# One VectorE multiply over two neighbouring PSUM slots in the scan of a fused four-layer network

## The chip, the cores and the metric

The kernel is one program on one core of a Trainium2 chip. The metric is the device time of one execution in microseconds (us); several executions are timed and their median is used. The engines are named as the profile names them: PE (TensorE, matrix multiply), DVE (VectorE), ACT (ScalarE), POOL (GpSimd), and SP, which issues most of the transfers (DMA).

## The reference, cut to what matters

The reference is a network of four layers on a batch of 16 images of 96 channels and 56x56 pixels: a masked convolution block, a block with a selective state-space scan, and two Fourier-mixing blocks with small feed-forward nets. The change touches only the scan. For each image, each of four scan orders and each of 192 channels there are 16 states, and every state is a first-order recurrence along the 3136 pixels:

```
h[n, t] = exp(dt[t] * A[n]) * h[n, t-1] + u[t] * B[n, t]      n = 0..15
y[t]    = sum over n of C[n, t] * h[n, t]
```

`u` (the input times dt) and `dt` differ by channel, `B` and `C` are shared by the channels.

## The kernel before

The program runs phases one after the other; between two phases all engines meet. `scan_phase` (L1212) is the longest. Its work is 48 blocks of 128 rows (3 for each of the 16 images; the loop variable is `k`), each scanned in two directions `d`. A direction has 3136 pixels in NSC = 4 pieces of SC = 784, and 16 states, so S = 64 steps (piece c, state n), which are taken four at a time: G = 16 groups `g` for a direction and PG = 32 groups for a `k`. `by_groups` unrolls the 32 groups of one `k` for every engine; the first `k` is written out and the other 47 run in a loop.

The four steps of a group have roles, in this order: FIRST, BY_POOL, SECOND, THIRD. Each step needs the row B[n] replicated over the 128 partitions, the product u*B, the decay exp(dt*A), the scan itself, the product with C, and the sum into y:

- PE replicates B with two bf16 matmuls (512 and 272 columns) into a slot of PSUM (`replicate_b`, L1359), and adds up the products with C into `psY` with fp32 matmuls (`add_up`, L1372).
- `psB` is `[128, 3, 1024]` fp32: three slots of two banks each, of which 784 columns are used. Which slot a step uses comes from `slot(g, role)`: with turn t in 0, 1, 2, FIRST is in slot t, SECOND in t+1, BY_POOL in t+2, THIRD again in t (all modulo 3). The turns are `[g % 3 for g in range(31)] + [2]`: over 32 groups turn 0 comes 11 times, turn 1 ten times, turn 2 eleven times, the last group (g = 31) among them.
- ACT writes the decays (`decay`, L1419), to SBUF (`da`) or, for BY_POOL, to PSUM; it copies the BY_POOL row of B to SBUF (`copy_b`, L1407), where POOL multiplies it by u (L1507).
- DVE multiplies the other three rows by u in place in PSUM (`times_b`, L1465) and does all four scans (`scan`, L1484), in the order FIRST product, SECOND product, scan FIRST, scan BY_POOL, THIRD product, scan SECOND, scan THIRD.
- POOL multiplies every h with C (`times_c`, L1515).
- SP loads dt, u and the rows of B and C.

The engines are tied by counting semaphores. PE raises `b_ready` once for each replicated row: BY_POOL, FIRST, SECOND, THIRD. DVE raises `db_ready` once for each of its products and `h_ready` once for each scan. A scan of the roles FIRST, SECOND and THIRD waits for `da_ready`, `hc_ready`, `db_ready` up to its own product, and, in the pieces c > 0, `h_ready` of 16 steps before. PE waits for `h_ready` before it overwrites a slot: in an ordinary group the slot of FIRST is free after scan SECOND of the group before, and the same wait frees SECOND's. In the last group of each `k` (g = 31) the turn is 2 behind a group of turn 0, and there the slot in which the BY_POOL row is replicated is that of the last scan of the group before.

Of the kernel before, what the change touches and what calls it, by code (L numbers as in the profile page):

```python
# [11 lines left out]
ALU = mybir.AluOpType  # L12
# [11 lines left out]
NS = 16  # L24
# [5 lines left out]
SC = L // 4  # L30
# [9 lines left out]
def after(q):  # L40

    return q + 1 + AHEAD


def room(q, depth):

    return q + 1 + AHEAD - depth


def landed(n, dmas=1):  # L50

    return 16 * dmas * (n + 1)
# [1159 lines left out]
def scan_phase(nc, B, dt_dram, u_dram, b_dram, bc_dram, a_dram, sel_dram, w, y_dram):  # L1212


    with Phase(nc, "scan") as p:
        dt = [p.sb(f"dt{s}", [128, L]) for s in range(2)]
        u = [p.sb(f"u{s}", [128, L]) for s in range(2)]
# [11 lines left out]
        psB = p.ps("psB", [128, 3, 1024])  # L1229
# [4 lines left out]
        b_ready = p.sem("b_ready")  # L1234
# [3 lines left out]
        db_ready = p.sem("db_ready")  # L1238
# [12 lines left out]
        G = S // 4  # L1251
        PG = 2 * G
        FIRST, BY_POOL, SECOND, THIRD = range(4)
        turn_of = [g % 3 for g in range(PG - 1)] + [2]

        def slot(g, role):

            return (turn_of[g % PG] + {FIRST: 0, BY_POOL: 2, SECOND: 1, THIRD: 0}[role]) % 3
# [13 lines left out]
        def multiplied(k, d, g, role):  # L1272

            return 3 * ((2 * k + d) * G + g) + {FIRST: 0, SECOND: 1, THIRD: 2}[role]

        def copied(k, d, g):

            return (2 * k + d) * G + g

        def by_groups(eng, group, lag):  # L1280


            def turn(k):
                for d in range(2):
                    for g in range(G):
                        def earlier(step, back, d=d, g=g):
                            i = 4 * g - back
                            if i >= 0:
                                step(k, d, i)
                            elif d == 1:  # L1290
                                step(k, 0, S + i)
                            elif not isinstance(k, int):
                                step(k - 1, 1, S + i)
                        group(k, d, g, earlier)
            turn(0)
            with eng.Fori(1, T) as k:
                turn(k)
            for step in lag:
                step(T - 1, 1)
        block = p.block()  # L1300

        def span(d, c):

            return SC * (c if d == 0 else NSC - 1 - c)
# [150 lines left out]
        @block.vector  # L1455
        def _(dve):
            dve.sem_inc(db_ready, AHEAD)
            dve.sem_inc(h_ready, AHEAD)

            def times_b(k, d, g, role):  # L1460
                i = 4 * g + role
                t0 = span(d, i // NS)
                dve.wait_ge(b_ready, after(4 * copied(k, d, g) + {FIRST: 1, SECOND: 2, THIRD: 3}[role]))
                db = psB[:, slot(d * G + g, role), 0:SC]
                dve.tensor_tensor(db, u[d][:, t0:t0 + SC], db, ALU.mult).then_inc(db_ready, 1)  # L1465

            def scan(k, d, g, role):
                i = 4 * g + role
                c, n, q = i // NS, i % NS, (2 * k + d) * S + i
                dve.wait_ge(da_ready, after(q))  # L1470
                dve.wait_ge(hc_ready, room(q, NS))
                ps = psB[:, slot(d * G + g, role), 0:SC]
                if role == BY_POOL:
                    dve.wait_ge(dbsb_ready, after(copied(k, d, g)))
                    decay, db = ps, bsb
                else:
                    m = multiplied(k, d, g, role)
                    dve.wait_ge(db_ready, after(m))
                    decay, db = da[:, (3 * g + {FIRST: 0, SECOND: 1, THIRD: 2}[role]) % 2], ps
                way = slice(None, None, -1) if d else slice(None)  # L1480
                last = 0 if d else SC - 1
                if c > 0:
                    dve.wait_ge(h_ready, room(q, NS))
                dve.tensor_tensor_scan(h[:, n, way], decay[:, way], db[:, way],  # L1484
                                       0.0 if c == 0 else h[:, n, last:last + 1], ALU.mult, ALU.add).then_inc(h_ready, 1)

            def group(k, d, g, earlier):
                if g == 0:
                    dve.wait_ge(loaded[d], landed(k, LOADS))
                times_b(k, d, g, FIRST)  # L1490
                times_b(k, d, g, SECOND)
                scan(k, d, g, FIRST)
                scan(k, d, g, BY_POOL)
                times_b(k, d, g, THIRD)
                scan(k, d, g, SECOND)
                scan(k, d, g, THIRD)
            by_groups(dve, group, [])

        @block.gpsimd
# [1098 lines left out]
```

## Time and profile before

| | |
|---|---|
| Median of 3 executions | 27301.1 us (27282.5 to 27319.03) |
| The profiled execution | 27321.28 us, its span 27319.5 us |
| DVE busy over the span | 22328.0 us (82%) |
| PE busy | 21075.0 us (77%) |
| POOL busy | 15249.4 us (56%) |
| ACT busy | 12969.2 us (47%) |
| Granted TensorE clock, mean | 0.939 of full speed |

The profile is one execution, so sums of durations are to be set against 27321 us. "Busy" counts each record's length; on DVE two neighbouring records can overlap, the next beginning before the one before has ended, so a sum of lengths can be more than the time that passes. Where two instructions follow each other without a pause, the time that one costs is the distance from its start to the next start. In a timeline, neighbouring records of one kind are merged, "x2" with the length from the first start to the last end.

### The profile page before, as it was taken

Reading aid. Unit: us, or ns where it says so; the run is one execution under the profiler, and the core shown is the slowest. Engines: PE = TensorE matmul, PEld = TensorE weight load, DVE = VectorE, ACT = ScalarE, POOL = GpSimd, SP = SyncE. Lnnn points to the kernel's source line nnn. Section 1 sums busy time; section 2 is a strip of 40 time slices with the busy share of each in tenths; the row PEclk is TensorE's granted clock in tenths of the full one; section 3 lists DMA queues with packets and bytes.
Section 4 is the critical chain, followed back from the end, with each engine's and each line's share of the span. In section 5 each row is a group of like instructions: output and inputs, shape, how many; then the busy total and the mean of one; then the engine's idle time right before and its main releaser. Section 6 shows DMA issues by size and latency. Waiting matters only on the chain. (4 is left out here: it accounts for less than half of the span.)

```text
span 27319.5 us, 288429 instructions
## 1 busy us (share of the span) xinstructions
PE 21075.0 (77%) x72027; PEld 10581.8 (39%) x72027; DVE 22328.0 (82%) x22077; ACT 12969.2 (47%) x16503; POOL 15249.4 (56%) x8804
## 2 busy tenths in 40 slices
PE   6888899776777777777777777777777368978888
PEld 2333344222333333333333333333333123575575
DVE  7778620888999999999999999999999763475676
ACT  1222331986444444444444444444444245555556
POOL 1222100002999999999999999999999420002003
PEclk9999999888999999999999999999999789987988
DMA  1000264777888888888888888888888893345435
GB/s 40 15 11 15 66 130 96 229 238 221 199 196 199 197 200 199 196 200 197 199 199 195 200 197 199 199 195 199 198 198 200 221 242 85 99 94 82 113 80 87
DMA packets 1999824, 4320.32 MB, mean 158 GB/s; under 512 B 654263, under 2 KB 927447, under 8 KB 1945722
## 3 DMA queue, kind: packets, MB, share of 16 engines
q1 hardware_dynamic: 1962586, 4162.02, 67.2%
q10 hardware_dynamic: 36096, 147.74, 1.6%
q14 instruction: 994, 8.14, 0.1%
q8 instruction: 148, 2.42, 0.0%
HBM read 3507.55 MB, written 801.75 MB: 158 GB/s over the span
## 5 line engine op out<-in xcount | busy, mean ns | idle before, releaser
L1515 POOL TENSOR_TENSOR scan_c_then_hc<-scan_h,scan_c_then_hc 128x784 f32<-128x784 f32 x6144 | 11210.8, 1848 | 623.5 <-DVE scan_h L1484 617.8
L1372 PE MATMUL scan_psY<-scan_c_then_hc,scan_ident 128*128 128x512 f32 (+1 forms) x24576 | 8950.2, 496 | 5.4 <-ACT scan_y L1429 4.7
L1419 ACT ACTIVATE scan_da<-scan_dt,scan_at 128x784 f32<-128x784 f32 x4608 | 4345.9, 943 | 3982.0 <-DVE scan_h L1484 3982.0
L1484 DVE TENSOR_TENSOR_SCAN scan_h<-scan_da,scan_h,scan_psB 128x784 f32<-128x784 f32 x3456 | 6231.3, 1830 | 0.0
L1359 PE MATMUL scan_psB<-scan_brow,scan_sel 96*128 96x512 bf16 (+1 forms) x12288 | 2876.6, 337 | 3816.5 <-DVE scan_h L1484 3742.7
L1372 PEld LDWEIGHTS scan_psY<-scan_c_then_hc,scan_ident 128*128 128x128 f32 x24576 | 4376.6, 192 | 3682.2 <-issue 3020.4
L1507 POOL TENSOR_TENSOR scan_b_then_db<-scan_u,scan_b_then_db 128x784 f32<-128x784 f32 x1536 | 2847.8, 1854 | 3903.1 <-ACT scan_b_then_db L1407 3748.5
L1465 DVE TENSOR_TENSOR scan_psB<-scan_u,scan_psB 128x784 f32<-128x784 f32 x4608 | 4281.2, 958 | 273.1 <-PE scan_psB L1359 216.2
L1359 PEld LDWEIGHTS scan_psB<-scan_brow,scan_sel 96*128 96x128 bf16 x12288 | 840.3, 98 | 5843.6 <-DVE scan_h L1484 5522.7
L646 DVE SCALAR_TENSOR_TENSOR l_psD<-l_grid,l_wdw,l_psD 128x896 f32<-128x896 f32 (+1 forms) x1920 | 1985.0, 1039 | 582.6 <-PE l_psD L451 525.6
L2370 POOL TENSOR_TENSOR output_tiny<-output_bq 128x1 f32<-128x1 f32 x224 | 95.0, 424 | 4216.7 <-DVE output_h L2422 4216.7
L1407 ACT ACTIVATE scan_b_then_db<-scan_psB 128x784 f32<-128x784 f32 x1536 | 1264.6, 823 | 2481.1 <-PE scan_psB L1359 2481.1
L1484 DVE TENSOR_TENSOR_SCAN scan_h<-scan_psB,scan_h,scan_b_then_db 128x784 f32<-128x784 f32 x1152 | 2097.9, 1821 | 0.0
L1484 DVE TENSOR_TENSOR_SCAN scan_h<-scan_da,scan_psB 128x784 f32<-128x784 f32 x1152 | 2008.1, 1770 | 0.0
L535 POOL TENSOR_TENSOR l_grid<-l_up,l_dil 128x448 f32<-128x448 f32 (+1 forms) x560 | 626.7, 1125 | 2445.1 <-ACT l_up L493 2238.7
L1419 ACT ACTIVATE scan_psB<-scan_dt,scan_at 128x784 f32<-128x784 f32 x1536 | 1409.8, 918 | 1131.3 <-DVE scan_h L1484 1131.3
L451 PE MATMUL l_psD<-l_grid,l_diag 128*128 128x448 f32 x3360 | 1510.9, 588 | 229.1 <-ACT l_h L514 224.8
L1053 PE MATMUL dt_psT<-dt_raw,dt_wdt 128*128 128x448 f32 x1344 | 757.4, 714 | 463.1 <-ACT dt_raw L1073 463.0
L451 PEld LDWEIGHTS l_psD<-l_grid,l_diag 128*128 128x128 f32 x3360 | 657.8, 204 | 1040.8 <-issue 767.3
L873 PE MATMUL conv_ps<-conv_x,conv_band 112*112 112x424 f32 (+3 forms) x2688 | 982.6, 528 | 31.6 <-DMA conv_band<-dw_pad 31.6
L514 ACT ACTIVATE l_h<-l_psD,l_cur 128x896 f32<-128x896 f32 (+1 forms) x320 | 320.8, 1002 | 1287.7 <-DVE l_psD L646 1286.5
L855 DVE MEMSET conv_pad<- 1x1 f32 x96 | 5.7, 59 | 944.6 <-ACT conv_o L888 943.5
(247 smaller groups left out, 25945.6 us busy)
## 6 DMA issues: line engine op xcount, KB each, us to landing
scan_c_then_hc<-bc_rows SPq DMA_DIRECT2D x3072, 784.0 KB, 9.0
scan_dt<-dt SPq DMA_DIRECT2D x384, 392.0 KB
scan_u<-u SPq DMA_DIRECT2D x384, 392.0 KB
dt<-dt_dt SPq DMA_DIRECT2D x96, 896.0 KB, 4.0
u<-dt_u SPq DMA_DIRECT2D x96, 896.0 KB, 5.9
spectrum_y<-first_step SPq DMA_DIRECT2D x64, 1218.0 KB
y<-scan_y ACTq DMA_DIRECT2D x192, 392.0 KB, 8.3
scan_brow<-b_rows SPq DMA_DIRECT2D x384, 147.0 KB
```

Of the source, the lines that this page charges most:

```text
L451: mm = pe.matmul(psD[:, c % 4, :, 0:W], diag[:, t, k], grid[:, (t + s * NT) % 2, r0:r0 + 8, k % 3:k % 3 + W], start=k == 0, stop=k == TAPS ...
L646: v.scalar_tensor_tensor(a, grid[:, (t + s * NT) % 2, r0:r0 + 8 * nc_, k % 3:k % 3 + W], wdw[:, t, k:k + 1], a, ALU.mult, ALU.add).then_in ...
L873: mm = pe.matmul(out[:, :, lo:lo + n_], band[s][:, k], x[s][:, bs, lo + d:lo + d + n_], start=j == 0, stop=j == KSZ - 1)
L1053: mm = pe.matmul(psT[:, m % 2, t, 0:CH], wdt[:, m // NCH, t], raw[:, r, half], start=True, stop=True)
L1359: mm = pe.matmul(psB[:, out, lo:hi], sel[d][:, n, :], brow[d][:, t0 + lo:t0 + hi], start=True, stop=True)
L1372: mm = pe.matmul(psY[:, lo:hi], ident[:], hc[:, i % CR, lo:hi], start=n == 0 and d == 0, stop=n == NS - 1)
L1407: act.activation(bsb[:], psB[:, slot(d * G + g, SECOND), 0:SC], ACT.Copy).then_inc(bsb_ready, 1)
L1419: act.activation(out, dt[d][:, t0:t0 + SC], ACT.Exp, bias=0.0, scale=at[d][:, n:n + 1]).then_inc(da_ready, 1)
L1465: dve.tensor_tensor(db, u[d][:, t0:t0 + SC], db, ALU.mult).then_inc(db_ready, 1)
L1484: dve.tensor_tensor_scan(h[:, n, way], decay[:, way], db[:, way], 0.0 if c == 0 else h[:, n, last:last + 1], ALU.mult, ALU.add).then_inc(h ...
L1507: pool.tensor_tensor(bsb[:], u[d][:, t0:t0 + SC], bsb[:], ALU.mult).then_inc(dbsb_ready, 1)
L1515: pool.tensor_tensor(c, h[:, n], c, ALU.mult).then_inc(hc_ready, 1)
```

## The change

FIRST's and SECOND's products are made by one function. It waits once, for the third replicated row of the group (SECOND's). Where SECOND's slot is the one right behind FIRST's (turns 0 and 1), one DVE instruction multiplies both slots: its in and out operand is `psB[:, s1:s1 + 2, 0:SC]` (2 x 784 columns, 240 columns skipped between them), and u is read twice through a broadcast. It raises `db_ready` by 2. Where the slots are 2 and 0 (turn 2), the two products remain two instructions, behind the one wait. THIRD's product, the scans and the other engines are as before.

```diff
-            def times_b(k, d, g, role):
-                i = 4 * g + role
-                t0 = span(d, i // NS)
-                dve.wait_ge(b_ready, after(4 * copied(k, d, g) + {FIRST: 1, SECOND: 2, THIRD: 3}[role]))
-                db = psB[:, slot(d * G + g, role), 0:SC]
+            def first_and_second_times_b(k, d, g):
+                t0 = span(d, 4 * g // NS)
+                dve.wait_ge(b_ready, after(4 * copied(k, d, g) + 2))
+                s1, s2 = slot(d * G + g, FIRST), slot(d * G + g, SECOND)
+                if s2 != s1 + 1:
+                    for out in (s1, s2):
+                        db = psB[:, out, 0:SC]
+                        dve.tensor_tensor(db, u[d][:, t0:t0 + SC], db, ALU.mult).then_inc(db_ready, 1)
+                    return
+                db = psB[:, s1:s1 + 2, 0:SC]
+                both = u[d][:, t0:t0 + SC].rearrange("p (o l) -> p o l", o=1).to_broadcast([128, 2, SC])
+                dve.tensor_tensor(db, both, db, ALU.mult).then_inc(db_ready, 2)
+
+            def third_times_b(k, d, g):
+                t0 = span(d, 4 * g // NS)
+                dve.wait_ge(b_ready, after(4 * copied(k, d, g) + 3))
+                db = psB[:, slot(d * G + g, THIRD), 0:SC]
                 dve.tensor_tensor(db, u[d][:, t0:t0 + SC], db, ALU.mult).then_inc(db_ready, 1)
...
             def group(k, d, g, earlier):
                 if g == 0:
                     dve.wait_ge(loaded[d], landed(k, LOADS))
-                times_b(k, d, g, FIRST)
-                times_b(k, d, g, SECOND)
+                first_and_second_times_b(k, d, g)
                 scan(k, d, g, FIRST)
                 scan(k, d, g, BY_POOL)
-                times_b(k, d, g, THIRD)
+                third_times_b(k, d, g)
                 scan(k, d, g, SECOND)
                 scan(k, d, g, THIRD)
```

## Rows read from the trace of the kernel before

**Rows 1.** The page: busy tenths of DVE and POOL in 40 slices.

```profile
DVE  7778620888999999999999999999999763475676
POOL 1222100002999999999999999999999420002003
```

**Rows 2.** The page: groups of the scan (count, busy us, mean ns, idle before).

```profile
L1515 POOL TENSOR_TENSOR scan_c_then_hc<-scan_h,scan_c_then_hc 128x784 f32<-128x784 f32 x6144 | 11210.8, 1848 | 623.5 <-DVE scan_h L1484 617.8
...
L1484 DVE TENSOR_TENSOR_SCAN scan_h<-scan_da,scan_h,scan_psB 128x784 f32<-128x784 f32 x3456 | 6231.3, 1830 | 0.0
...
L1507 POOL TENSOR_TENSOR scan_b_then_db<-scan_u,scan_b_then_db 128x784 f32<-128x784 f32 x1536 | 2847.8, 1854 | 3903.1 <-ACT scan_b_then_db L1407 3748.5
L1465 DVE TENSOR_TENSOR scan_psB<-scan_u,scan_psB 128x784 f32<-128x784 f32 x4608 | 4281.2, 958 | 273.1 <-PE scan_psB L1359 216.2
```

**Rows 3.** Busy time by stretch, in the scan (x: instructions).

```profile
core 0: us, PE busy (x) PEld busy (x) DVE busy (x) ACT busy (x) POOL busy (x), PEclk, DMA share, GB/s
12000.00:12096.00 96.00, 72.41 (x248) 34.69 (x247) 96.00 (x72) 48.25 (x55) 91.62 (x52) 1.00 0.90 194
```

**Rows 4.** Timeline of DVE, one ordinary group (start us, length us).

```profile
12281.12 1.83 DVE L1465 TENSOR_TENSOR scan_psB<-scan_u,scan_psB 128x784 f32<-128x784 f32 x2
12282.87 1.84 DVE L1484 TENSOR_TENSOR_SCAN scan_h<-scan_da,scan_h,scan_psB 128x784 f32<-128x784 f32 x1
12284.62 1.82 DVE L1484 TENSOR_TENSOR_SCAN scan_h<-scan_psB,scan_h,scan_b_then_db 128x784 f32<-128x784 f32 x1
12286.36 0.95 DVE L1465 TENSOR_TENSOR scan_psB<-scan_u,scan_psB 128x784 f32<-128x784 f32 x1
12287.23 3.57 DVE L1484 TENSOR_TENSOR_SCAN scan_h<-scan_da,scan_h,scan_psB 128x784 f32<-128x784 f32 x2
12290.72 1.83 DVE L1465 TENSOR_TENSOR scan_psB<-scan_u,scan_psB 128x784 f32<-128x784 f32 x2
```

**Rows 5.** L1465 alone (ns min/median/max).

```profile
L1465 DVE TENSOR_TENSOR scan_psB<-scan_u,scan_psB x4608: 947/955/980, 6614.9 to 21520.1; 128x784 f32<-128x784 f32 x192
```

**Rows 6.** Timeline of DVE in the dt phase: a 1568-column multiply.

```profile
5916.41 1.78 DVE L1178 TENSOR_TENSOR dt_b_packed<-dt_b_packed,dt_b_pieces 128x1568 f32<-128x1568 f32 x1
5918.11 0.62 DVE L1172 TENSOR_TENSOR dt_u<-dt_dt,dt_x 128x448 f32<-128x448 f32 x1
```

**Rows 7.** Timeline of DVE in layer 0: L632 waits for L630's result, the next L630 doesn't.

```profile
750.67 0.62 DVE L630 TENSOR_TENSOR l_out<-l_out,l_mask 96x448 f32<-96x448 f32 x1
751.32 0.62 DVE L632 TENSOR_TENSOR l_out<-l_out,l_x 96x448 f32<-96x448 f32 x1
751.86 0.62 DVE L630 TENSOR_TENSOR l_out<-l_out,l_mask 96x448 f32<-96x448 f32 x1
```

**Rows 8.** Layer 0: six taps in PSUM, each waiting for the one before; forms of L646.

```profile
689.00 1.16 DVE L646 SCALAR_TENSOR_TENSOR l_psD<-l_grid,l_wdw,l_psD 128x896 f32<-128x896 f32 x1
690.07 0.68 DVE L609 TENSOR_SCALAR l_mask<-l_psM,l_bmask 128x448 bf16<-128x448 f32 x1
...
1015.59 7.11 DVE L646 SCALAR_TENSOR_TENSOR l_psD<-l_grid,l_wdw,l_psD 128x896 f32<-128x896 f32 x6
1022.61 0.68 DVE L609 TENSOR_SCALAR l_mask<-l_psM,l_bmask 128x448 bf16<-128x448 f32 x1
...
L646 DVE SCALAR_TENSOR_TENSOR l_psD<-l_grid,l_wdw,l_psD 128x896 f32<-128x896 f32 x1440 | 1657.8, 1155 | 568.5 <-PE l_psD L451 525.6
L646 DVE SCALAR_TENSOR_TENSOR l_psD<-l_grid,l_wdw,l_psD 128x448 f32<-128x448 f32 x480 | 330.5, 688 | 14.1
```

**Rows 9.** Layer 0: a dependent instruction behind more than one wait.

```profile
1060.38 0.68 DVE L609 TENSOR_SCALAR l_mask<-l_psM,l_bmask 128x448 bf16<-128x448 f32 x1
1061.30 2.19 DVE L617 TENSOR_TENSOR l_wide<-l_mask 128x3248 bf16<-128x3248 bf16 x1 [0.24 <-DVE l_mask L609]
```

**Rows 10.** Groups with a broadcast input (L590) and with a transposed input (L1589).

```profile
L590 DVE TENSOR_TENSOR l_affg<-l_gcol,l_aff 128x80 f32<-128x80 f32 x4 | 1.0, 241 | 0.1
...
L1589 DVE TENSOR_TENSOR comb_o<-comb_o,comb_y 96x3136 f32<-96x3136 f32 x32 | 190.9, 5964 | 1.1
```

**Rows 11.** Timeline of an ordinary group: FIRST's and SECOND's rows, and their products.

```profile
12007.49 0.84 PE L1359 MATMUL scan_psB<-scan_brow,scan_sel 96*128 96x512 bf16 x4 [0.80 <-DVE scan_h L1484]
...
12009.09 1.83 DVE L1465 TENSOR_TENSOR scan_psB<-scan_u,scan_psB 128x784 f32<-128x784 f32 x2
```

**Rows 12.** Timeline of the last group of a k; a lone row's two matmuls for comparison.

```profile
12193.77 0.83 PE L1359 MATMUL scan_psB<-scan_brow,scan_sel 96*128 96x512 bf16 x4
...
12194.31 1.86 DVE L1465 TENSOR_TENSOR scan_psB<-scan_u,scan_psB 128x784 f32<-128x784 f32 x2 [3.71 <-PE scan_psB L1359]
...
12197.97 0.51 PE L1359 MATMUL scan_psB<-scan_brow,scan_sel 96*128 96x512 bf16 x2 [0.74 <-DVE scan_h L1484]
```

**Rows 13.** Waits of DVE in the scan (us in total, times, longest us).

```profile
DVE scan_psB L1465 <- PE scan_psB L1359: 216.2, 49, 26.5
...
DVE scan_psB L1465 <- issue: 56.8, 46, 1.7
```

## The prediction, made before the changed kernel ran

> **What bounds the kernel now.** I read the page's 40 slices first. DVE is at nine tenths or more in slices 11 to 31, and POOL in 11 to 30 [rows 1]; these slices of 683 us are the scan (its first product starts at 6614.9, its last at 21520.1 [rows 5]), the only phase that the change touches. The groups name the work there: four scans of 1.83 us and three products of 0.96 us for each group, and POOL's five multiplies of 1.85 us [rows 2]. The busy time by stretch then shows DVE busy for 96.00 of 96.00 us while POOL reaches 91.62 and PE and ACT stay far lower [rows 3]. So DVE sets the pace, and POOL would be next at 5 x 1.85 = 9.2 us for a group.
>
> The timeline says how tightly. One group runs from 12281.12 to 12290.72, 9.60 us, and its records overlap: each instruction begins before the one before has ended [rows 4]. What a product costs is therefore not its length. The third product starts at 12286.36 and the scan behind it at 12287.23: 0.87 us, against a length of 0.955 us [rows 4, 5]. The first two together cost 12282.87 - 12281.12 = 1.75 us [rows 4]; I take 1.745 for the pair, between that and twice 0.87. The overlap, 0.085 us, is possible because no instruction here waits for the one directly in front of it: scan FIRST needs the first product, and the second product stands between them. That is what the reader is to see in the timeline, for it is what the change touches.
>
> DVE stops only at the turn of a k: 49 waits for PE, 216.2 us in all, the longest (26.5) at the start of the phase, so 3.95 us for each of the other 48, and 46 short ones of 1.2 us at the loop's branch [rows 13].
>
> **How often.** Turns 0 and 1 make 21 of the 32 groups of a k. With 48 k that is 1008 groups with one instruction for two, and 528 with two as before.
>
> **The merged instruction by itself.** A column costs 1.042 ns: the two forms of the tap in layer 0 differ by 448 columns and by 1155 - 688 = 467 ns, and its wide form runs over two PSUM banks with a gap between them, as the merged product does [rows 8]. 784 columns are 0.817 us. So the merged product's length is 0.955 + 0.817 = 1.772 us; the 1568-column multiply of the dt phase lasts 1.78 [rows 6], my upper end (1.785). Reading u twice by a broadcast has one small row: 80 columns in 241 ns, that is 83 ns at the full rate and a fixed part of 158, so no slower rate [rows 10].
>
> **What stands behind it.** Now scan FIRST is the next instruction, and it waits for the product directly in front of it, in full. The trace has this situation elsewhere. In layer 0 L630 is followed by L632, which needs its result: 0.65 us from start to start; L632 is followed by an L630 that doesn't: 0.54 us, for the same 448 columns and the same length [rows 7]. The taps in PSUM say the same: six taps and the start of the L609 behind them take 1022.61 - 1015.59 = 7.02 us; the last, behind which L609 doesn't wait for it, takes 1.07 (690.07 - 689.00), so the five others take 1.19 each, their length of 1.155 and 0.035 on top [rows 8]. A direct dependence costs the overlap and a gap of 0.03 to 0.04 us, 0.12 us together.
>
> So from the merged product to scan FIRST: 1.772 + 0.035 = 1.807 us, where the pair took 1.745. The merge saves one start (1.745 - 1.70 = 0.045, by the 1568-column multiply, whose successor starts 1.70 us after it [rows 6]) and pays about 0.11 for the direct dependence. Net +0.062 us, and 1008 x 0.062 = +62 us. From both sides: 1.772 + 0.03 - 1.75 = +0.052 gives +52, and 1.785 + 0.04 - 1.74 = +0.085 gives +86. Nothing covers it, since DVE has no idle time in these groups [rows 3].
>
> The Trainium skill speaks against this. "VectorE: DVE Perf Modes", sections "The DRAIN you can't avoid" and "Rules for kernel authors", says that an instruction can't begin until the pipe of the one before has emptied in any case, that a semaphore behind each of eight copies costs nothing extra, and that one should minimize the number of instructions, not of semaphores. By that rule the merge keeps its saving and the direct wait is free. This trace doesn't agree: 0.65 against 0.54 us for equal instructions [rows 7].
>
> **The order of the waits.** In the pieces c > 0 the scan has another wait behind that for the product. If an instruction had to work off a further wait after the product's end, the nearest row is L617, which starts 0.24 us after the L609 it needs [rows 9]: 0.205 more than 0.035, in three groups of four, 1008 x 0.75 x 0.205 = +155 us. The lower end is nothing. I take nothing, because `h_ready` of 16 steps before has long been raised and the taps and L632 show the short gap; the upper end is kept as a rival.
>
> **The earlier wait for the second row.** The two products now wait for both rows in every group. In an ordinary group both are in PSUM at 12007.49 + 0.84 = 12008.33 and the product starts at 12009.09: 0.76 us to spare, so nothing in 1488 groups [rows 11]. In the last group of a k DVE stands waiting for just these rows. There the four matmuls run from 12193.77 to 12194.60; FIRST's two end after about 0.51, at 12194.28, and the product starts at 12194.31 [rows 12]. It will start 0.32 later: 48 x 0.32 = +15 us. The branch's wait behind it is unchanged, for it follows DVE's own last scan.
>
> **The others.** PE, ACT and POOL follow `h_ready` of DVE's scans and shift with it. POOL keeps 0.4 us free in a group and gets a little more. No transfer moves. One `db_ready` raise of 2 in place of two of 1 releases nobody but the scans.
>
> **Sum.** +62 + 15 = +77 us. Against the profiled execution: 27321 + 77 = 27398. That execution stood 20 us over the median, so for the median of several: 27301 + 77 = 27378, 0.28% slower. The likeliest case's own range, with the bounds above (+52 to +86, and +15): 27365 to 27405.
>
> **Rivals.**
> - *A: the direct dependence is hidden.* Scan FIRST starts as if independent, 1.70 us after the merged product: 1008 x -0.045 = -45, +15: 27271, no change that a measurement can tell. Rows 6 speak for the price, rows 7 and 8 against the mechanism. This is also what the skill's rule above gives. "Vector Engine (DVE) Microarchitecture Reference", section 5.2, adds about 75 ns for each instruction after overlap; by that figure the saving would be 76 us, an estimate, and with the 15 us the time 27240.
> - *B, the other side: the fixed part counts in full.* If the whole fixed part of a product's record (0.955 - 0.817 = 0.138 us) went with the instruction, 1008 x -0.138 + 15 = -124: 27177. It decides once a merge gains over (55 + 15) / 1008 = 0.070 us. Against it: starts that are 0.87 apart leave only 0.053 of that part to be saved [rows 4].
> - *C: the further wait shows.* 27378 + 155 = 27533 [rows 9].
> - *D: the access is slow.* The transposed input of L1589 costs 5964 / 3136 = 1.90 ns a column [rows 10]. At that rate 1568 columns cost 1.35 us more, 1008 times: about 28740. Both of our rows are contiguous, and the two-bank form of rows 8 runs at the full rate.
>
> **How the numbers follow.** The likeliest case has 0.70, A 0.16, B 0.04, C 0.07, D 0.03. A measurement of this kernel tells about 0.2% from no change: 55 us, so faster is below 27246 and slower above 27356. The likeliest case ends only 22 us above that line; I count 0.07 of its 0.70 as no change, if the gain of a start is larger than 0.045. Slower: 0.63 + 0.07 + 0.03 = 0.73. Same: 0.07 + 0.15 of A = 0.22. Faster: B, and 0.01 of A: 0.05. A range that holds 8 in 10 must take in A: 27260 to 27415, which leaves out B, C, D and a little of A and of the likeliest.
>
> **What would show it.** The merged product: 1008 records of 128x1568, 1.77 us long. From its start to scan FIRST's: 1.81 us, with a gap of 0.03 instead of an overlap. The group of 9.60 us becomes 9.66 for turns 0 and 1 and stays 9.60 for turn 2; all other distances on DVE stay. The wait for PE in the last group grows from 3.95 to 4.27 us. I am wrong if scan FIRST starts before the merged product has ended (A), if the gap is 0.2 us (C), if the merged length is far from 1.77 (D), or if distances elsewhere in the group shrink (B).

## The result, and the profile after

The changed kernel took 27409.27 us (median of 7 executions, 27346.71 to 27431.14) where the kernel before took 27319.03 us (7 executions, 27282.5 to 27357.45). The ratio is 1.003, with a 95% interval of 1.0021 to 1.0039: slower by 57 to 107 us. 77 us had been forecast. The forecast median of 27378 us stood on the median of three executions, 27301.1; over seven it is 27319.03, and 77 us more is 27396.

The profiled execution of the changed kernel is the fastest of its seven, 27346.71 us, only 25 us over the one of before. The two traces must therefore not be compared by their spans. On DVE the scan lasts from the first product's start to the last scan's end 14909.6 us before and 14987.4 us after, +77.8 us; what lies outside the scan took 12411.7 and 12359.3 us. In the eight kernels of this study that remainder lies between 12359 and 12451 us, though no line outside the scan differs. All that follows is read inside the scan.

The groups of the scan in the page of the kernel after (count, busy us, mean ns, idle before), to be set beside [rows 2]:

```profile
L1526 POOL TENSOR_TENSOR scan_c_then_hc<-scan_h,scan_c_then_hc 128x784 f32<-128x784 f32 x6144 | 11209.6, 1847 | 728.4 <-DVE scan_h L1496 723.6
...
L1496 DVE TENSOR_TENSOR_SCAN scan_h<-scan_da,scan_h,scan_psB 128x784 f32<-128x784 f32 x3456 | 6240.9, 1833 | 27.9 <-ACT scan_da L1419 3.0
...
L1471 DVE TENSOR_TENSOR scan_psB<-scan_u,scan_psB 128x1568 f32<-128x1568 f32 x1008 | 1788.0, 1774 | 58.3 <-issue 32.2
L1477 DVE TENSOR_TENSOR scan_psB<-scan_u,scan_psB 128x784 f32<-128x784 f32 x1536 | 1468.0, 956 | 0.0
L1467 DVE TENSOR_TENSOR scan_psB<-scan_u,scan_psB 128x784 f32<-128x784 f32 x1056 | 969.5, 963 | 214.8 <-PE scan_psB L1359 214.8
```

The 1008 merged products last 1.774 us each, 1772 ns in the median, exactly the length forecast. The group of the scans FIRST, SECOND and THIRD (c > 0), which had no idle time before, now has some. POOL waits more: 723.6 us for the scans where it was 617.8 [rows 2].

The timeline of DVE after, a merged group and a group of turn 2 behind it (start us, length us), to be set beside [rows 4]:

```profile
12281.84 1.77 DVE L1471 TENSOR_TENSOR scan_psB<-scan_u,scan_psB 128x1568 f32<-128x1568 f32 x1
12283.64 1.84 DVE L1496 TENSOR_TENSOR_SCAN scan_h<-scan_da,scan_h,scan_psB 128x784 f32<-128x784 f32 x1
12285.41 1.82 DVE L1496 TENSOR_TENSOR_SCAN scan_h<-scan_psB,scan_h,scan_b_then_db 128x784 f32<-128x784 f32 x1
12287.15 0.95 DVE L1477 TENSOR_TENSOR scan_psB<-scan_u,scan_psB 128x784 f32<-128x784 f32 x1
12288.01 3.57 DVE L1496 TENSOR_TENSOR_SCAN scan_h<-scan_da,scan_h,scan_psB 128x784 f32<-128x784 f32 x2
12291.51 1.83 DVE L1467 TENSOR_TENSOR scan_psB<-scan_u,scan_psB 128x784 f32<-128x784 f32 x2
12293.25 1.84 DVE L1496 TENSOR_TENSOR_SCAN scan_h<-scan_da,scan_h,scan_psB 128x784 f32<-128x784 f32 x1
```

The merged product ends at 12283.61 and scan FIRST starts at 12283.64: a gap of 0.03 us where every other neighbour overlaps. In the group of turn 2 the pair still costs 12293.25 - 12291.51 = 1.74. The merged group takes 12291.51 - 12281.84 = 9.67 us, 0.07 more than [rows 4]. Over the whole scan, from the starts in the timeline (pieces c > 0), the product's part (from its start to scan FIRST's) costs 1.744 us as a pair and 1.811 merged, scan FIRST 1.757 and 1.763, and a group 9.600 and 9.673.

The waits of DVE in the scan after, in the order of [rows 13] (us in total, times, longest us):

```profile
DVE scan_psB L1467 <- PE scan_psB L1359: 214.8, 48, 4.9
DVE scan_psB L1471 <- issue: 32.2, 46, 1.4
DVE scan_psB L1471 <- PE scan_psB L1359: 24.5, 1, 24.5
DVE scan_h L1496 <- ACT scan_da L1419: 3.0, 15, 0.2
```

The last line is of the first k and lists only its longer gaps; six more, of 0.13 us, are not in it. Two things were not forecast. The wait for PE in the last group of a k grew from 189.7 us (216.2 without the first, of 26.5) to 214.8, that is by 0.52 us each and not 0.32. And the waits at the loop's branch fell by about as much, from 56.8 to 32.2 us, so the two together are 246.5 us before and 247.0 after.

### The profile page after: what moved, and what is told of

Same layout as the page of the kernel before. It is cut to its first block and busy times, and to the rows that moved or that the text cites. A ratio compares the mean times of both kernels' runs of the same rounds, so it can differ in the third digit from the quotient of the medians.

```text
span 27344.8 us, 286923 instructions
## 1 busy us (share of the span) xinstructions
PE 21045.1 (77%) x72027; PEld 10566.3 (39%) x72027; DVE 22364.1 (82%) x21069; ACT 12967.3 (47%) x16503; POOL 15249.3 (56%) x8804
## 5 line engine op out<-in xcount | busy, mean ns | idle before, releaser
L1526 POOL TENSOR_TENSOR scan_c_then_hc<-scan_h,scan_c_then_hc 128x784 f32<-128x784 f32 x6144 | 11209.6, 1847 | 728.4 <-DVE scan_h L1496 723.6
L646 DVE SCALAR_TENSOR_TENSOR l_psD<-l_grid,l_wdw,l_psD 128x896 f32<-128x896 f32 (+1 forms) x1920 | 1984.7, 1038 | 566.8 <-PE l_psD L451 509.8
L1471 DVE TENSOR_TENSOR scan_psB<-scan_u,scan_psB 128x1568 f32<-128x1568 f32 x1008 | 1788.0, 1774 | 58.3 <-issue 32.2
L1477 DVE TENSOR_TENSOR scan_psB<-scan_u,scan_psB 128x784 f32<-128x784 f32 x1536 | 1468.0, 956 | 0.0
L1467 DVE TENSOR_TENSOR scan_psB<-scan_u,scan_psB 128x784 f32<-128x784 f32 x1056 | 969.5, 963 | 214.8 <-PE scan_psB L1359 214.8
```

What stands on the lines that cost most here:

```text
L646: v.scalar_tensor_tensor(a, grid[:, (t + s * NT) % 2, r0:r0 + 8 * nc_, k % 3:k % 3 + W], wdw[:, t, k:k + 1], a, ALU.mult, ALU.add).then_in ...
L1471: dve.tensor_tensor(db, both, db, ALU.mult).then_inc(db_ready, 2)
L1526: pool.tensor_tensor(c, h[:, n], c, ALU.mult).then_inc(hc_ready, 1)
```

## The experiments

All lengths of the scan below are on DVE, from the first product's start to the last scan's end, in each kernel's profiled execution.

**The wait alone.** The edit to the changed kernel:

```diff
-                if s2 != s1 + 1:
+                if True:
```

> Every group keeps two products of 784 columns; only the one wait for SECOND's row, ahead of both, is taken over from the changed kernel. Theory (the merge's cost is the direct dependence behind the wide product, the wait costs only in the last group of a k): groups stay at 9.60 us; the wait for PE in the 48 last groups grows from 3.95 us by 0.3 to 0.5 us, which is +15 to +25 us, and the wait at the loop's branch (1.24 us) either stays or gives it back, so the scan is 0 to 25 us longer than before and the total lies within 0.1% of before. Rival (the early wait is what made the change slow): scan +60 to +80 us, 0.25% slower.

Measured: ratio to before 0.9998 (0.9987 to 1.0009). The scan took 14907.4 us, 2 us less than before. Its groups are 9.60 us. Its waits in the scan, the first one of the phase left out:

```profile
DVE scan_psB L1467 <- PE scan_psB L1359: 226.2, 48, 4.9
DVE scan_psB L1467 <- issue: 14.8, 37, 1.1
```

The early wait does cost what it must in the last group, 36.5 us in all, where 15 to 25 had been expected; and the wait at the branch behind it is 42.0 us shorter. The rival, that the early wait made the change slow, is out.

**The merge alone.** The merged groups as in the change; in turn 2 each product waits for its own row again:

```diff
-                dve.wait_ge(b_ready, after(4 * copied(k, d, g) + 2))
                 s1, s2 = slot(d * G + g, FIRST), slot(d * G + g, SECOND)
                 if s2 != s1 + 1:
-                    for out in (s1, s2):
+                    for n, out in ((1, s1), (2, s2)):
+                        dve.wait_ge(b_ready, after(4 * copied(k, d, g) + n))
...
                     return
+                dve.wait_ge(b_ready, after(4 * copied(k, d, g) + 2))
                 db = psB[:, s1:s1 + 2, 0:SC]
```

> The merge as in the changed kernel in turns 0 and 1, but in turn 2 each product waits for its own row, as before. Theory: merged groups 9.67 us, +0.073 each, 1008 times: scan +74 us over before, 0.27% slower, and the wait for PE in the last groups stays at 3.95 us. If the branch's wait shrinks here too (from 1.24 to about 0.7 us), its change belongs to the shorter instruction stream; if it stays at 1.24, it belonged to the later start of the last group. Rival (the early wait is what made the change slow): scan within 20 us of before.

Measured: ratio 1.0042 (1.0028 to 1.0056), the scan 14990.7 us, +81.1 over before, with merged groups of 9.67 us. The waits for PE in the last groups (48 waits, 190.7 us) and at the branch (46, 57.6 us) are those of before. So the whole loss is the merge's, and the branch's shorter wait in the changed kernel comes with the early wait, not with the shorter stream of instructions.

**The dependence alone.** Nothing is merged; as in the run with the wait alone, but with SECOND's product first:

```diff
-                    for out in (s1, s2):
+                    for out in (s2, s1):
...
-            return 3 * ((2 * k + d) * G + g) + {FIRST: 0, SECOND: 1, THIRD: 2}[role]
+            return 3 * ((2 * k + d) * G + g) + {FIRST: 1, SECOND: 0, THIRD: 2}[role]
```

> Two products of 784 columns in every group behind one wait, as in the run with the wait alone, but SECOND's product comes first and FIRST's second, so that scan FIRST waits for the product directly ahead of it; nothing is merged. Theory: the two products cost 0.87 + 0.956 + 0.035 = 1.86 us to the start of scan FIRST where they cost 1.744, +0.12 us, and with 0.006 on scan FIRST a group of 9.72 to 9.73 us; 1536 groups: scan +185 to +195 us over before, 0.7% slower. Rival (a wait on the instruction directly ahead is free, and the wide instruction itself is slower than two): groups of 9.60 us, the time of the run with the wait alone.

Measured: ratio 1.0073 (1.006 to 1.0085), the scan 15094.0 us, +184.4 over before and +186.6 over the run with the wait alone. The timeline of DVE in this kernel, one group of a piece c = 0:

```profile
12309.75 1.83 DVE L1467 TENSOR_TENSOR scan_psB<-scan_u,scan_psB 128x784 f32<-128x784 f32 x2
12311.61 1.78 DVE L1496 TENSOR_TENSOR_SCAN scan_h<-scan_da,scan_psB 128x784 f32<-128x784 f32 x1
```

The pair has its old length, 1.83, but the scan starts 1.86 us after it began, behind its end at 12311.58. Over 1027 groups with c > 0 the pair's part is 1.867 us in place of 1.744, and the group 9.730. This is the cleanest of the experiments: the same instructions on the same data, only their order differs, and 0.12 us is lost in every group.

**Another step behind the merged product.** The steps are numbered so that scan BY_POOL comes first, and the slots are fixed:

```diff
-        FIRST, BY_POOL, SECOND, THIRD = range(4)
-        turn_of = [g % 3 for g in range(PG - 1)] + [2]
+        BY_POOL, FIRST, SECOND, THIRD = range(4)
...
-            return (turn_of[g % PG] + {FIRST: 0, BY_POOL: 2, SECOND: 1, THIRD: 0}[role]) % 3
+            return {FIRST: 0, SECOND: 1, BY_POOL: 2, THIRD: 2}[role]
...
-                replicate_b(k, d, g, BY_POOL, slot(d * G + g, SECOND))
+                replicate_b(k, d, g, BY_POOL, slot(d * G + g, FIRST))
                 earlier(add_up, 5)
-                pe.wait_ge(h_ready, freed(k, d, g, FIRST))
-                replicate_b(k, d, g, FIRST, slot(d * G + g, FIRST))
                 pe.wait_ge(bsb_ready, after(copied(k, d, g)))
+                replicate_b(k, d, g, FIRST, slot(d * G + g, FIRST))
+                pe.wait_ge(h_ready, freed(k, d, g, SECOND))
                 replicate_b(k, d, g, SECOND, slot(d * G + g, SECOND))
...
-                scan(k, d, g, FIRST)
                 scan(k, d, g, BY_POOL)
+                scan(k, d, g, FIRST)
```

ACT's copy, its decays and `freed_by` follow the new order.

> Another order: scan BY_POOL comes ahead of scan FIRST (steps are numbered in that order), and the slots no longer rotate: FIRST 0, SECOND 1, BY_POOL's decay and THIRD 2, so all 1536 groups merge, a scan that doesn't need the product stands behind it, and no wait at the end of a k is left. Theory: the merged product costs 1.69 to 1.70 us to the next start instead of 1.744, so groups of 9.55 us where before had 9.60, -0.05 x 1536 = -75 us, and the 48 waits of 4.0 us go, -190 us; together -265 us, 1.0% faster. Rival (a wide product costs more than two whatever stands behind it, its start to the next start 1.80): groups of 9.66 us, -190 + 90 = -100 us. Rival (PE's or ACT's rows come late in the new order): waits in every group, and slower.

Measured: 26997.13 us, ratio 0.9883 (0.9868 to 0.9898). The scan took 14583.7 us, -325.9 against before. The timeline of DVE:

```profile
12304.25 1.78 DVE L1470 TENSOR_TENSOR scan_psB<-scan_u,scan_psB 128x1568 f32<-128x1568 f32 x1
12305.94 1.84 DVE L1495 TENSOR_TENSOR_SCAN scan_h<-scan_psB,scan_h,scan_b_then_db 128x784 f32<-128x784 f32 x1
12307.70 1.82 DVE L1495 TENSOR_TENSOR_SCAN scan_h<-scan_da,scan_h,scan_psB 128x784 f32<-128x784 f32 x1
12309.44 0.96 DVE L1476 TENSOR_TENSOR scan_psB<-scan_u,scan_psB 128x784 f32<-128x784 f32 x1
12310.31 3.58 DVE L1495 TENSOR_TENSOR_SCAN scan_h<-scan_da,scan_h,scan_psB 128x784 f32<-128x784 f32 x2
12313.80 1.77 DVE L1470 TENSOR_TENSOR scan_psB<-scan_u,scan_psB 128x1568 f32<-128x1568 f32 x1
```

The same wide product, still 1.77 to 1.78 us long, now costs 1.69: the scan behind it starts while it is being finished. The group is 12313.80 - 12304.25 = 9.55 us. And DVE's waits are nearly gone:

```profile
DVE scan_psB L1470 <- PE scan_psB L1358: 28.2, 1, 28.2
DVE scan_psB L1470 <- issue: 5.4, 9, 1.3
```

Without these waits 189.7 us (PE, all but the phase's first wait) and 51 us (branch) are saved. The groups make up most of the other 85: 9.541 us in place of 9.600 in the pieces c > 0, 9.336 in place of 9.358 in c = 0. I had expected 75 us of the groups, 190 of PE and nothing of the branch.

**The same order in pairs.** The one edit is that of the first experiment, made to this kernel.

> The same order and fixed slots with two products of 784 columns in every group. Theory: groups of 9.60 us and no waits at the end of a k: -190 us against before, 0.7% faster, and 75 us slower than the merged one of this order: the merge gains 0.05 us for each group once nothing waits directly behind it. Rival: as fast as the merged one or faster.

Measured: 27100.73 us, ratio 0.9918 (0.9905 to 0.9932), the scan 14693.1 us. Over 1117 groups (c > 0) the pair's part is 1.743 us and the group 9.602; merged, over 1136 groups, they are 1.683 and 9.541. The merge therefore gains 0.061 us for each of these 1152 groups, and 0.048 for each of the 384 with c = 0 (9.384 to 9.336): 70 + 18 = 88 of the 109 us between the two scans. The branch's wait, 22.9 against 5.4 us, is 17 more.

**The waits in another order.** In the changed kernel, scan FIRST's wait for its product is written ahead of the others:

```diff
+                if role == FIRST:
+                    dve.wait_ge(db_ready, after(multiplied(k, d, g, role)))
                 dve.wait_ge(da_ready, after(q))
                 dve.wait_ge(hc_ready, room(q, NS))
...
-                    dve.wait_ge(db_ready, after(m))
+                    if role != FIRST:
+                        dve.wait_ge(db_ready, after(m))
```

> The changed kernel, but scan FIRST's wait for its product is written ahead of its waits for the decay, for POOL and for the step 16 back, so that the wait which ends last is followed by others. In the changed kernel 15 groups of the first, written-out k have a gap of 0.20 us between product and scan, all others 0.03. Theory (what stands behind the wait that ends last must be worked off after it): the gap becomes about 0.20 us in the looped k as well, +0.17 us in 987 merged groups, +165 us over the changed kernel, about 0.9% slower than before in all. Rival (the 0.20 us of the first k come from the late decay that the profile names): groups of 9.67 us and the time of the changed kernel.

Measured: 27587.44 us, ratio 1.0102 (1.0081 to 1.0123), the scan 15173.0 us, +185.6 over the changed kernel's. The timeline of DVE:

```profile
12310.06 1.80 DVE L1471 TENSOR_TENSOR scan_psB<-scan_u,scan_psB 128x1568 f32<-128x1568 f32 x1 [0.76 <-issue]
12312.07 1.79 DVE L1499 TENSOR_TENSOR_SCAN scan_h<-scan_da,scan_psB 128x784 f32<-128x784 f32 x1 [0.22 <-DVE scan_psB L1471]
```

The product ends at 12311.86 and the scan starts at 12312.07, 0.2 us later, and so in all 987 merged groups of the looped k (811 + 133 + 43 below); the product's part is 1.997 us over 653 groups with c > 0. The waits of this kernel:

```profile
DVE scan_h L1499 <- ACT scan_da L1419: 177.5, 811, 0.2
DVE scan_h L1499 <- DVE scan_psB L1471: 28.8, 133, 0.2
DVE scan_h L1499 <- POOL scan_c_then_hc L1529: 9.5, 43, 0.2
```

The profile names ACT's decay 811 times, but neither the decay nor its time was touched: only the order of the waits was. The releaser that really ended last is the product. The first, written-out k shows the mirror image: in the changed kernel all 21 of its merged groups have the longer gap, the 15 with c > 0 one of 0.20 us and the 6 with c = 0 one of 0.13; here all 21 have 0.03 to 0.04. The rival, a late decay, is out.

The trace also shows in which order DVE's queue works off the waits, and it is not the order of the kernel's text. In the changed kernel the text has the wait for the step 16 back (`h_ready`, L1495, in the pieces c > 0) behind that for the product. The queue's instructions at that line, for a looped group (the one of the timeline above, whose product runs from 12281.84 to 12283.61) and for a group of the first k (product from 6632.62 to 6634.40, scan at 6634.60):

```profile
L1495 DVEq EVENT_SEMAPHORE  x1: 21/21/21, 12281.5 to 12281.5; - x1
L1495 DVEq EVENT_SEMAPHORE  x1: 50/50/50, 6634.5 to 6634.5; - x1
```

In the looped k this wait is worked off before the product starts, and the scan itself holds the wait for the product, the last one. In the first k the wait for the product is an instruction of its own ahead of it, and this one follows. In all 1008 merged groups of the changed kernel and of this run, the gap is 0.03 to 0.04 us where the scan itself holds the wait for the product, and 0.13 us or more where it doesn't.

## Why the prediction was right, and where it wasn't

- *DVE sets the pace and nothing covers an added cost there.* Right: each kernel's scan followed the sum of its DVE starts.
- *The merged product's own length*, 1.772 us: right, 1.774. The two-bank access and the broadcast of u cost nothing, so rival D is out.
- *The direct dependence costs overlap and gap.* Right, and shown apart from the merge by the swapped pair: +0.12 us, as the taps of layer 0 had said [rows 8]. Rival A is out. The rule from "VectorE: DVE Perf Modes" in the Trainium skill, section "The DRAIN you can't avoid", that a semaphore behind each instruction costs nothing extra, doesn't hold here where the next instruction waits for the one directly ahead: 1.744 against 1.867 us for the same two products.
- *Product to scan FIRST*, 1.807 us: measured 1.811 in the mean, 1.807 without the first k. Net +0.067 in place of +0.062.
- *The start that is saved*, 0.045 us: mis-sized. Where the next scan doesn't wait, the merge gains 0.061 (1.743 against 1.683). The 0.045 came from the 1568-column multiply of the dt phase, SBUF to SBUF, and the instruction behind it [rows 6]. It didn't disturb the sum, which went by length and gap. "Vector Engine (DVE) Microarchitecture Reference" in the Trainium skill, section 5.2, gives about 75 ns as an instruction's fixed cost after overlap; the 61 ns measured are nearer to it than my 45.
- *Scan FIRST's own cost* unchanged: missed, it takes 1.763 in place of 1.757 us, 6 us in all.
- *No further wait behind the one that ends last.* Right for the looped k in what came of it, wrong in the reason, and so luck. I took the wait for the step 16 back to cost nothing because it has long been met. Waits long met do cost 0.19 us when the queue works them off behind the product's, as the last experiment shows; in the looped k of the changed kernel the queue works them off ahead of it. In the first k it doesn't, and there the gap is 0.20 us in 15 groups, the size that L617 showed [rows 9], and 0.13 in 6, about 3 us in all. Rival C was a true mechanism with nearly the right price, and the order in which the queue works off the waits decides where it applies.
- *The early wait, +15 us.* This step failed, twice. The wait grew by 25.1 us and not 15, and I wrote that the branch's wait behind it is unchanged, where it fell by 24.6 us. The term's true value is about zero; the run with the wait alone gave -2.

Why the wait grew by more can be seen in TensorE's clock, and already in the trace of before. I took the 0.32 us from one last group, in which the four matmuls of FIRST's and SECOND's rows take 0.83 us [rows 12]. They take 0.83 to 0.86 in 27 of the 48 last groups of the kernel before; in the other 21 they take 1.51, and SECOND's row is complete not 0.33 but 0.65 us after FIRST's. One of the 21:

```profile
15300.30 1.51 PE L1359 MATMUL scan_psB<-scan_brow,scan_sel 96*128 96x512 bf16 x4
```

Over all 48 that gives 22.7 us, most of the 25.1 measured; the term was mis-sized because it was read from one instance. After the change 25 of the 48 take 1.49 to 1.51 us, 16 under 0.9 and 7 between, and with the wait alone 47 of the 48 take 1.49 to 1.51, which makes 31.0 of the 36.5 us by which that run's wait grew.

The two cases, by the busy time of each engine in a stretch. First the kernel before, while PE replicates the rows of the last group of [rows 12] (the stretch, its length, busy PE, weight load, DVE, ACT and POOL, then the granted clock as a share of full speed, DMA share and GB/s):

```profile
12190.60:12192.00 1.40, 1.34 (x3) 0.69 (x4) 0.00 (x0) 0.40 (x1) 0.00 (x0) 0.50 0.00 0
12192.00:12193.70 1.70, 1.70 (x4) 0.81 (x3) 0.00 (x0) 1.70 (x3) 1.19 (x1) 0.52 0.00 0
12193.70:12194.70 1.00, 1.00 (x6) 0.60 (x5) 0.39 (x1) 1.00 (x2) 1.00 (x2) 1.00 0.00 0
```

and of the kernel after, a last group too:

```profile
12200.00:12201.40 1.40, 1.32 (x3) 0.69 (x4) 0.02 (x1) 0.38 (x1) 0.00 (x0) 0.50 0.00 0
12201.40:12203.10 1.70, 1.70 (x4) 0.81 (x3) 0.00 (x0) 1.70 (x3) 1.18 (x1) 0.50 0.00 0
12203.10:12204.80 1.70, 1.70 (x6) 0.84 (x5) 0.00 (x0) 1.26 (x2) 1.70 (x2) 0.50 0.00 0
12204.80:12206.00 1.20, 1.20 (x4) 0.54 (x3) 1.14 (x2) 0.00 (x0) 1.20 (x2) 0.82 0.76 146
```

In both, PE has stood still for 4.28 us and comes back at 1.2 GHz (0.50). In the first it has 2.4 GHz again when FIRST's and SECOND's rows are due; in the second it has 1.2 GHz until they are done, and the timeline shows the four matmuls in 1.51 us:

```profile
12203.32 1.51 PE L1359 MATMUL scan_psB<-scan_brow,scan_sel 96*128 96x512 bf16 x4
```

Both cases occur in both kernels, as counted above. What decides the moment of the clock's return was not tried.

The sum, then: 1008 x 0.067 = 68 us from the product's part (0.067 from the mean of 1.811, which has the longer gaps of the first k in it), 6 from scan FIRST, 25 - 25 at the end of a k, and 3 because the second group of each k starts 0.07 us later behind the branch: 77, and the scan grew by 77.8. That my 77 is the same figure is partly luck: I had the product's part 6 us too cheap, scan FIRST 6 and the k's second group 3, and the early wait 15 us too dear. The measured median of 27409 lies only 6 us inside the stated range of 27260 to 27415 and 4 above the likeliest case's own, 27405; of the 31 us over 27378, 18 are the median of before, which stood on three executions.

What stays open is why the branch gives the time back. From the end of the last scan before the wait for PE to the first product of the next k, before and after both take 14.9 us in the mean of the 46 looped k with a branch behind them, with the wait alone 14.8, and with the swapped pair 14.5. The trace has the branch itself. DVE's queue, one k of the kernel before, the branch and the next instruction behind it:

```profile
L1296 DVEq COMPARE_BRANCH  x1: 63/63/63, 12821.9 to 12821.9; - x1
L1296 DVEq FUSED_REGOPS  x1: 63/63/63, 12826.2 to 12826.2; - x1
```

In every kernel that waits for PE at the end of a k, the branch is worked off 1.54 us before the last scan starts, so its place has not moved, as the prediction said. What changed is the time from the branch's end to the next instruction: 4.29 us in the mean before, 4.24 with the merge alone, 3.69 after, 3.39 with the wait alone and with the swapped pair. About 3.3 us of it lie behind the last scan; the rest is the wait. That it is shorter because something runs on while DVE waits for PE is not shown either: the two kernels with fixed slots have no such wait, and there it is 2.87 (merged) and 3.27 us (pairs). No run here shows what sets it.

## What to carry to other kernels

Merging two instructions saves one start (0.06 us here) but can place the consumer directly behind its producer, which cost 0.12 us here; look at what stands between them before merging, and put an independent instruction there. The second thing is that the wait that ends last should be the last that the engine's queue works off: then the consumer started 0.03 us after its producer's end, otherwise after 0.13 to 0.22. The order in the kernel's text is no guide to it, as the looped and the written-out k differed with the same text; look in the trace at what the queue does. A wait should be priced from all its instances and not from one, here 0.33 us in 27 of them and 0.65 in 21. And a term that is hidden behind an existing wait should be followed to the next wait after it, which may give it back.

## What the runs showed of the hardware that was not expected

- A wait that the queue works off ahead of other waits costs about 0.19 us more than the same wait in last place (the product's part 1.997 against 1.807 us), although the others had long been met.
- The profile names a releaser that didn't end the wait: 811 times ACT's decay, where moving only the order of waits made the gap.
- The wait at a loop's branch is no fixed cost: 1.2 us before, 0.7 after, 0.4 with the wait alone, and only 9 such waits of 0.6 us in the fastest kernel. Of the four computing engines' queues two are slow to pass the branch: in the kernel before DVE's took 4.3 us in the mean to the next instruction and POOL's 5.0, PE's 0.06 and ACT's 0.2.
- PE's granted clock in an ordinary stretch was 0.96 in the fastest kernel (12000 to 12096 us), which has no wait at the end of a k, where before it was 1.00 [rows 3]. The scan was still the fastest: PE has slack there.
